# Graph stages of a two-layer network on one core: mask merging, relational scores, shifted scores, router logits and edge counts

### What does this kernel compute?

```python
# L0 graph attention: scores of each node, and a softmax over the edges into a node
e = leaky_relu(a1[src] + a2[dst], 0.2)
m = segment_max(e, dst); ee = exp(e - m[dst])
alpha = ee / segment_sum(ee, dst)[dst]
agg = segment_sum(alpha[:, :, None] * ft[src], dst)
...
# L0 mixture of experts: router over the normalized rows
logits = flat @ router_w.T          # 1250 x 768 by 768 x 8
probs = softmax(logits); top_w, top_i = top_k(probs, 2)
...
# L1 relational attention, run with 4 heads of 192 and then with 1 head of 768
xr = einsum('nd,rdf->rnf', x, W)    # three relations
qi = xr[etype, dst] @ q; kj = xr[etype, src] @ k
alpha = leaky_relu(qi + kj, 0.2); m = segment_max(alpha, dst)
e = exp(alpha - m[dst]); a = e / (segment_sum(e, dst)[dst] + 1e-16)
out = segment_sum(a[:, :, None] * xr[etype, src], dst) + b
```

### What does the change do?

The masks of row tile n are merged two key steps later than before, and those of the last two tiles in `project_gat`. The relational scores are computed with the score weights as the loaded (stationary) operand and 250 to 504 tokens streamed per matmul, then transposed back. The router's logits are computed in the same way, beside the layer norm ahead of the routing. The shifted scores are turned and written to a DRAM tensor of their own before the last four (in rg2 eight) value tiles of `greatest`, not at the start of `attend`. The counts are loaded there per row tile and unit on SyncE's queue, six steps ahead, and not in four pieces at the start. ScalarE makes the first expert's high part in place of GpSimd; GpSimd zeroes one padding column of rg2's operands. `attend_wide` has the same edits as `attend`, and `WideRelationValues` those of `RelationValues`.

```diff
+MERGED = NT - 2
...
-                if k % 3 == 1 and k > 1:
+                if k % 3 == 1 and 0 <= k // 3 - 1 < MERGED:
                     load_masks(k // 3 - 1)
             send_counts(KT // 3 - 1)
-            load_masks(KT // 3 - 1)
             sp.wait_ge(x_in, 48)
+            for i in range(2):
+                sp.wait_ge(far_out[i], KT // 2 * 32)
             for i in range(2):
                 sp.wait_ge(counts_out[i], KT // 6 * 32)
...
-                if k % 3 == 2 and k > 2:
-                    merge(k // 3 - 1)
-            merge(KT // 3 - 1)
-            dve.wait_ge(merged, KT // 3)
+                if k % 3 == 1 and k >= 7:
+                    merge(k // 3 - 2)
+            dve.wait_ge(merged, MERGED)
...
+            if other:
+                other.vector(dve)
...
+                if other:
+                    other.turn_weights(pe)
...
+                    if other and t >= 1:
+                        other.tensor(pe, t - 1, copied)
+                if other:
+                    other.tensor(pe, NT - 1, copied)
+                    other.finish(pe)
...
+            for i in range(MORE):
+                n = MERGED + i
+                for a, b in SPLIT:
+                    sp.dma_start(counts[i][a:b, :].bitcast(BF16).rearrange("d (r s) -> d r s", r=R),
+                                 g.far_dram[(n * TP + a) * R:(n * TP + b) * R, :].rearrange("(d r) s -> d r s", r=R)
+                                 ).then_inc(counts_in[i], 16)
             for t in range(NT):
-                if t >= 3:
+                i = MORE + t
+                if i >= 3:
+                    sp.wait_ge(merged, min(MORE, i - 2))
+                if i >= 3 + MORE:
                     sp.wait_ge(summed, t - 2)
                 for a, b in SPLIT:
-                    sp.dma_start(counts[t % 3][a:b, :], g.counts_dram[a:b, t, :]).then_inc(counts_in[t % 3], 16)
+                    sp.dma_start(counts[i % 3][a:b, :], g.counts_dram[a:b, t, :]).then_inc(counts_in[i % 3], 16)
...
+            for i in range(MORE):
+                n = MERGED + i
+                mask = counts[i][:, :].bitcast(BF16).rearrange("d (r s) -> d r s", r=R)
+                dve.wait_ge(counts_in[i], 32)
+                link(dve.tensor_tensor(g.far_u[:, n, :], mask[:, 0, :], mask[:, 1, :], op=ALU.min))
+                dve.tensor_tensor(g.far_u[:, n, :], g.far_u[:, n, :], mask[:, 2, :], op=ALU.min).then_inc(merged, 1)
             for t in range(NT):
-                dve.wait_ge(counts_in[t % 3], t // 3 * 32 + 32)
-                by_rel = counts[t % 3][:, :].rearrange("p (d r) -> p r d", r=R)
+                i = MORE + t
+                dve.wait_ge(counts_in[i % 3], i // 3 * 32 + 32)
+                by_rel = counts[i % 3][:, :].rearrange("p (d r) -> p r d", r=R)
                 link(dve.tensor_tensor(g.counts_u[:, t, :], by_rel[:, 0, :], by_rel[:, 1, :], op=ALU.add))
                 dve.tensor_tensor(g.counts_u[:, t, :], g.counts_u[:, t, :], by_rel[:, 2, :],
                                   op=ALU.add).then_inc(summed, 1)
                 dve.wait_ge(made, t + 1)
                 dve.tensor_copy(ks[:, t, :], score_ps[t % 2][0:TP, 0:H])
...
+        scoresT = s.sb(f"{tag}_rowsT", [2 * CH if score_of else CH, N])
+        rowsT = scoresT[0:CH, :]
...
+            pe.wait_ge(shift_ready, 1)
+            for t in range(NT):
+                last = pe.transpose(turn_ps[:, t // 4, (t % 4) * TP:(t % 4 + 1) * TP],
+                                    shifted[:, t, :, :].rearrange("p a c -> p (a c)"), g.ident[0:TP, 0:TP])
+            last.then_inc(shift_turned, 1)
+
+        def keep_shifted(act):
+
+            act.wait_ge(out_done, 16)
+            act.wait_ge(low_done, 1)
+            act.wait_ge(scored, 1)
+            act.wait_ge(shift_turned, 1)
+            for j, (t0, t1) in enumerate(groups):
+                act.activation(scoresT[:, t0 * TP:t1 * TP], turn_ps[:, j, 0:(t1 - t0) * TP], ACT.Copy
+                               ).then_inc(shift_copied, 1)
+
...
-                    out = score_ps[:, t * 2 * CH:(t + 1) * 2 * CH]
+                for j, (t0, t1) in enumerate(groups):
+                    out = turn_ps[:, j, 0:(t1 - t0) * STEP]
                     for c in range(KC):
                         if in_parts:
-                            last = three(pe, out, tile(c, t), [x[:, c, :] for x in weight_parts], c == 0, c == KC - 1)
+                            last = three(pe, out, [x[:, c, :] for x in weight_parts], tile(c, t0, t1),
+                                         c == 0, c == KC - 1)
                         else:
-                            last = pe.matmul(out, tile(c, t)[0], weights[:, c, :, :, :].rearrange("p i r h -> p (i r h)"),
-                                             start=(c == 0), stop=(c == KC - 1))
+                            last = pe.matmul(out, weights[:, c, :, :, :].rearrange("p i r h -> p (i r h)"),
+                                             tile(c, t0, t1)[0], start=(c == 0), stop=(c == KC - 1))
+                last.then_inc(turned, 1)
+
+                pe.wait_ge(copied, 3)
+                for t in range(NT):
+                    last = pe.transpose(score_ps[:, t * 2 * CH:(t + 1) * 2 * CH], scoresT[:, t * TP:(t + 1) * TP],
+                                        g.ident[0:2 * CH, 0:2 * CH])
                 last.then_inc(scored, 1)
-                pe.wait_ge(scores_out, 1)
-            for t in range(NT):
-                last = pe.transpose(turn_ps[:, t // 4, (t % 4) * TP:(t % 4 + 1) * TP], ks[:, t, :],
-                                    g.ident[0:TP, 0:TP])
-            last.then_inc(turned, 1)
+            else:
+                for t in range(NT):
+                    last = pe.transpose(turn_ps[:, t // 4, (t % 4) * TP:(t % 4 + 1) * TP], ks[:, t, :],
+                                        g.ident[0:TP, 0:TP])
+                last.then_inc(turned, 1)
...
             act.wait_ge(turned, 1)
-            act.activation(rowsT[:, 0:8 * TP].rearrange("p (a b) -> p a b", a=2), turn_ps[:, 0:2, 0:4 * TP],
-                           ACT.Copy).then_inc(copied, 1)
-            act.activation(rowsT[:, 8 * TP:N], turn_ps[:, 2, 0:2 * TP], ACT.Copy).then_inc(copied, 1)
-
+            for j, (t0, t1) in enumerate(groups):
+                act.activation(scoresT[:, t0 * TP:t1 * TP].rearrange("p (a b) -> p a b", b=TP),
+                               turn_ps[:, j, 0:(t1 - t0) * STEP].rearrange("p (a b) -> p a b", b=STEP)[:, :, 0:TP],
+                               ACT.Copy).then_inc(copied, 1)
+
+            if score_of:
+                act.wait_ge(scores_out, 1)
             act.activation(ks_low[:, :, :], ks[:, :, :], ACT.Copy, scale=0.2).then_inc(low_scaled, 1)
...
+            if score_of:
+                sp.wait_ge(shift_copied, 3)
+                sp.dma_start(g.shift_dram[0:2 * CH, :], scoresT[:, :]).then_inc(shift_out, 16)
+                sp.wait_ge(shift_out, 16)
...
+            dve.wait_ge(copied, 3)
+            dve.tensor_reduce(out=low[:, :], in_=rowsT, op=ALU.min, axis=AX_X).then_inc(low_done, 1)
             if score_of:
                 dve.wait_ge(scored, 1)
                 parts = score_ps[:, 0:NT * 2 * CH].rearrange("p (t i c) -> p t i c", i=2, c=CH)
-                dve.tensor_copy(qd[:, :, :], parts[:, :, 0, :])
-                dve.tensor_copy(ks[:, :, :], parts[:, :, 1, :]).then_inc(scores_out, 1)
-            dve.wait_ge(copied, 2)
-            dve.tensor_reduce(out=low[:, :], in_=rowsT[:, :], op=ALU.min, axis=AX_X).then_inc(low_done, 1)
+                dve.tensor_copy(qd[:, :, :], parts[:, :, 1, :])
+                dve.tensor_copy(ks[:, :, :], parts[:, :, 0, :]).then_inc(scores_out, 1)
...
+            dve.nop().then_inc(shift_ready, 1)
...
+            if n == R * NT - 4:
+                self.turn_late(pe)
...
-COUNT_PIECES = ((0, 1), (1, 3), (3, 6), (6, NT))
+COUNTS_AHEAD = 6
...
-        def load_counts(engine, k):
-            t0, t1 = COUNT_PIECES[k]
+        def load_counts(sp, i):
+
+            u, t = i // per_unit, i % per_unit // R
+            if i % R or u >= -(-NT // span):
+                return
+            k0, k1 = [units[u][1] * TP * R, min(units[u][1] + span, NT) * TP * R]
             for a, b in SPLIT:
-                engine.dma_start(counts_all[a:b, t0:t1, :], g.counts_dram[a:b, t0:t1, :]).then_inc(counts_in[k], 16)
+                sp.dma_start(counts_all[a:b, t, k0:k1], g.counts_dram[a:b, t, k0:k1]).then_inc(counts_in[t], 16)
...
-            for t in range(NT):
-                last = pe.transpose(turn_ps2[:, t // 4, (t % 4) * TP:(t % 4 + 1) * TP],
-                                    shifted[:, t, :, :].rearrange("p a c -> p (a c)"), g.ident[0:TP, 0:TP])
-            last.then_inc(turned, 1)
-            pe.wait_ge(copied, 2)
...
-            act.wait_ge(turned, 1)
-            act.activation(shiftedT[:, 0:8 * TP].rearrange("p (a b) -> p a b", a=2), turn_ps2[:, 0:2, 0:4 * TP],
-                           ACT.Copy).then_inc(copied, 1)
```

(152 more changed lines are left out.)

73 lines of the change are left out of this document (22 added, 51 removed).

### What did one profiled run look like?

How to read it: one execution, slowest core, us unless ns; L and a number is a source line. 1 busy time by engine, 2 the same in 40 slices (tenths; PEclk the granted TensorE clock), 3 DMA queues, 4 the chain that set the end, 5 groups by cost and what they waited for, 6 DMA issues and landing times. The chain is left out here.

```text
span 3492.8 us, 36157 instructions
## 1 busy us (share of the span) xinstructions
PE 2803.9 (80%) x12912; PEld 2116.2 (61%) x12913; DVE 2087.4 (60%) x3230; ACT 1289.4 (37%) x1718; POOL 313.8 (9%) x148
## 2 busy tenths in 40 slices
PE   7654793888845984997699997895999779998869
PEld 3433793233344983554699997895788645565554
DVE  6434698999943544891688894801676863114351
ACT  2343222988710001112588882212555610003210
POOL 0000000000025853000000000510000000000002
PEclk9876755999956995998899995997999879999959
DMA  2343643411006545533523221526332511000021
GB/s 73 89 117 93 174 150 118 170 44 45 15 28 188 194 140 161 201 106 118 142 79 100 78 79 53 193 91 173 118 91 91 166 39 55 27 27 1 1 80 45
DMA packets 166538, 344.98 MB, mean 99 GB/s; under 512 B 27602, under 2 KB 92344, under 8 KB 164872
## 3 DMA queue, kind: packets, MB, share of 16 engines
q1 hardware_dynamic: 120532, 236.69, 22.2%
q10 hardware_dynamic: 36892, 90.84, 8.0%
q0 software_dynamic: 8960, 15.41, 1.7%
HBM read 259.93 MB, written 82.91 MB: 98 GB/s over the span
## 5 line engine op out<-in xcount | busy, mean ns | idle before, releaser
L1184 PE MATMUL rg1a_acc<-rg1a_values,rg1a_high 125*125 125x193 f32 x2400 | 410.7, 335 | 65.6 <-DMA rg1a_values<-values_dram 40.5
L1184 PEld LDWEIGHTS rg1a_acc<-rg1a_values,rg1a_high 125*125 125x125 f32 x2400 | 405.6, 193 | 70.8 <-DMA rg1a_values<-values_dram 43.4
L1357 PE MATMUL gat_acc<-far_u,gat_ft 125*65 125x512 f32 x720 | 289.6, 545 | 74.7 <-DVE far_u L1421 74.3
L1233 DVE TENSOR_TENSOR rg1a_high<-rg1a_high,rg1a_lowb 125x625 f32<-125x625 f32 x240 | 194.3, 810 | 149.6 <-ACT rg1a_lowb L1209 132.3
L1357 PEld LDWEIGHTS gat_acc<-far_u,gat_ft 125*65 125x65 f32 x720 | 95.5, 144 | 265.0 <-issue 173.4
L1846 PE MATMUL rg2a_acc<-rg2a_value_part,rg2a_wts_part 125*125 125x512 f32 x600 | 208.2, 347 | 50.6 <-DVE rg2a_wts_part L1611 41.1
L980 PE MATMUL rg_out<-rg_w,rg_hT 128*125 128x384 f32 x720 | 233.9, 488 | 0.0
L1208 ACT ACTIVATE rg1a_high<-rg1a_rows,rg_ks 125x625 f32<-125x625 f32 x240 | 196.5, 819 | 86.8 <-PE rg1a_acc L1184 64.1
L342 PE MATMUL sums<-src_hot,key_hot 125*125 125x512 bf16 (+1 forms) x618 | 147.9, 376 | 94.6 <-DVE key_hot L286 92.7
L1847 PE MATMUL rg2a_acc<-rg2a_value_part,rg2a_wts_part 125*125 125x512 f32 x600 | 208.4, 347 | 0.0
L1848 PE MATMUL rg2a_acc<-rg2a_value_part,rg2a_wts_part 125*125 125x512 f32 x600 | 206.7, 344 | 0.0
(11 more groups left out here) (432 smaller groups left out, 5389.5 us busy)
## 6 DMA issues: line engine op xcount, KB each, us to landing
rg2a_values<-values_dram SPq DMA_DIRECT2D x90, 384.0 KB, 3.1
rg1a_values<-values_dram SPq DMA_DIRECT2D x240, 96.0 KB, 1.9
rg_mask<-far_dram SPq DMA_DIRECT2D x60, 312.5 KB, 3.3
moe_raw<-in_L_ffn_w SPq DMA_DIRECT2D x16, 1152.0 KB, 8.1
gat_rows<-rows_dram SPq DMA_DIRECT2D x12, 1250.0 KB, 6.0
rg1a_rows<-rows_dram SPq DMA_DIRECT2D x24, 625.0 KB, 7.1
relw_chunk<-in_L_gnn_W ACTq DMA_DIRECT2D x36, 384.0 KB, 3.2
sorted_dram<-gat_zeros SPq DMA_DIRECT2D x30, 384.0 KB, 11.0
```

The costliest lines, as they stand in the source:

```text
L1184: last = pe.matmul(tile_of(u, d), wts[i % HB][:, d * TP:(d + 1) * TP], stream[i % 4][:, :], start=first and d % per_bank == 0, stop=final, ...
L1233: dve.tensor_tensor(high[i % HB][:, 0:w], high[i % HB][:, 0:w], lowb[i % LB][:, 0:w], op=ALU.max).then_inc(max_done, 1)
L1357: last = pe.matmul(acc[h % 2][0:WIDTH, b, 0:c1 - c0], ft[:, t, h, :], wts[i % HB][:, c0:c1], start=(t == 0), stop=(t == NT - 1))
```

### How long did it take before?

| what | value |
|---|---|
| time, median of 3 runs | 3490.26 us (3484.83 to 3490.93) |
| time of the profiled execution | 3494.58 us |
| its span | 3492.8 us |
| TensorE matmul busy | 2803.9 us (80%) |
| VectorE busy | 2087.4 us (60%) |
| ScalarE busy | 1289.4 us (37%) |
| GpSimd busy | 313.8 us (9%) |

### What happened to the run time?

Faster: a run takes 5.3% less time than it did.

| | before | after |
|---|---|---|
| median of the runs | 3488.59 us (3484.83 to 3490.93, 4 runs) | 3304.26 us (3298.07 to 3308.76, 4 runs) |
| profiled execution, its span | 3494.58 us, 3492.8 us | 3298.07 us, 3296.3 us |

The ratio is 0.9471 (95% interval 0.9453 to 0.949): the change saves 184 us.

A forecast was written before the change was run, and what follows sets the result against it. The kernel was taken as a chain of stages, each counting by the wait that ends last in it. Masks 75, scores 25, router 20, shifted scores 20 and counts 15 us sum to 155 us: 3335 us, between 3295 and 3385.

The forecast's parts named there:

- counts: rg1a's value tiles: part of TensorE's 40.5 us wait comes from the big counts load at the start, now spread; 15 us saved.
- masks: Edge counting: merging two key steps later hides the loads; eight of ten VectorE stalls go nearly whole; 75 of 92.7 us saved.
- scores: rg1 and rg2 relational scores: loaded weights and streamed tokens shorten VectorE's 38.1 and 30.0 us waits; 25 us saved for both layers.
- shifted scores: Start of both attention stages: the write, transposes and copies go from ScalarE's 14.4 and 14.5 us waits, load stays; 20 us saved.
- router: Router's logits: the 25.5 us wait goes beside the layer norm, the turning back stays; 20 us saved.
- The way to the other side: Small counts loads delay value tiles, late turn holds TensorE, masks' stalls move to TensorE: about 3505 us; slower given chance 0.02.

### Why was the prediction right?

Forecast were 3335 us, 155 us saved, between 3295 and 3385 us. Measured were 3304.26 us, 184 us saved: direction and range hold, the sum was 29 us short. Of its five terms three came out larger (counts by 30 us, masks by 9, scores by 8) and two smaller (shifted scores by 18, router by 13). That these partly cancel, and the total stays near the forecast, is luck.

- **Masks: forecast 75 us, measured 84 us. This is the main cause, nearly half of the gain.** While the edges are counted VectorE sets the pace, and it stopped ten times for masks it had only just asked for, 92.7 us in all. With the masks part alone undone in the changed kernel the time was 3388.58 us, 84 us more, and VectorE waited 92.5 us again against 7.4. With all ten merges left in the counting stage, but two key steps late, the time was 3309.27 us, so the later place is the gain, and moving the last two merges is worth 5 us by the medians and 2.5 by the traces, within the scatter. The forecast took the wait for the time. Two more terms, of which it said nothing, nearly cancel: without the stalls TensorE's granted clock in the stage was 0.96 to 0.97 in place of 0.84 and VectorE waited 18 us less for its sums, but at the stage's end VectorE now waits 13.9 us, in place of 0.5, for the last counts to be made and stored.
- **Counts: forecast 15 us, measured 45 us. This term failed by its size.** It was read from TensorE's own wait for rg1a's value tiles, 40.5 us over the whole stage, of which "a part" was taken, and rg2a was left out. With the whole counts loaded at the start again the kernel took 3349.59 us. The first unit of rg1a took 85.2 us in place of 65.4, that of rg2a 158.3 in place of 135.8, and the starts of the two stages 7 and 4 us more: in rg1a some 4 us for ScalarE's issues ahead of its first exponential and 3 us for the later arrival of the shifted scores. Loading only the first unit's columns at the start, 3317.74 us, left no stall in the units and cost only at the starts.
- **Scores: forecast 25 us, measured 33 us.** With the tokens as the loaded operand again the kernel took 3337.53 us. Three sizes of the forecast were off. It took 6 us for rg1's 7,500 streamed columns, by 0.325 us for 384 columns; but a plain float32 product is recorded as two matmuls, as the values' 720 records for 360 products show, and the stream took 12.75 us. For rg2 it took at most 19 us, and the stream took 12.4. So the two streams came to the 25 us it had taken for both, by luck. And of the waits of 38.1 and 30.0 us that left 43 us, from which it took another 18 for the added turn and copy. These cost nothing on the path: from the end of the score matmuls to the first value matmul it took 2.6 us in rg1 before and after, and 11.4 and then 10.8 us in rg2. In the traces the two score stretches are 37 us shorter.
- **Shifted scores: forecast 20 us for the two starts, measured 2 us when undone alone (3306.02 us), within the scatter.** This is the step that was wrong in kind. The written and reloaded shifted scores did delay the starts, but the waits of 14.4 and 14.5 us also held the reload, which stays, and ScalarE's issue of the counts, 3 us in rg1a, which belongs to the counts' part. And the transposes and copies were not hidden: they went in front of value matmuls that leave TensorE no idle time, where some 4 us of the 10 won at the starts were paid back. The traces leave 6 us of gain, of which the timed runs show 2; the difference stays open.
- **Router: forecast 20 us, about 7 us seen.** It was not undone alone, so this is read from the stretches. The logits came 12.9 us earlier, less than the 25.5 us of the old wait, because the streams sit between the layer norm's transposes: those take 18.8 us from first to last in place of 10.0. Then the routing behind it took 6.1 us longer, because two of VectorE's instructions stood beside GpSimd's (below).
- **The way to the other side did not come.** It was that the small counts loads on SyncE's queue delay the value tiles, the late turn holds TensorE, and the masks' stalls only move to TensorE. TensorE's wait for the value tiles fell from 40.5 to 20.2 us, its idle time ahead of the counting matmuls from 94.6 to 26.5 us, and the late turn cost it some 4 us.

The parts undone one by one give 84 + 45 + 33 + 2 = 164 us by the medians; with the router's 7 us 171 of 184 us are accounted for. By the ratios to the kernel before the four are 82, 44, 31 and 0 us. The rest is not assigned; single executions of one kernel differ by up to 19 us, so such sums are no finer than that. The stretches of the two traces place all of their 196.5 us: counting and projection 86.5, router 6.8, scores 36.9, the way to the end of the first units of both attention stages 60.0, all others 6.3.

### What carries over to other kernels?

A load whose answer is used by the very next instruction of the pacing engine costs its whole latency each time, so ask for it where it becomes possible and use it a step or two later: here ten such waits were 84 us. Load what a stage needs in the order and amount in which it needs it: counts taken whole at the start held small, urgent value tiles back by some 20 us in each of two stages, and having them issued ahead of the first exponential cost 7 and 4 us more. When a stall goes, look for what ends the stage next: here a wait of 13.9 us at its end. Before moving work "behind" another stage, ask which engine bounds that stage: put in front of matmuls that fill TensorE, some 4 of the 10 us won were paid there.

### What did the runs show of the hardware?

**The granted clock went with the form of the matmuls.** Windows (us, length, busy time and instructions of TensorE's matmuls, its loads, VectorE, ScalarE and GpSimd, granted clock, DMA share, GB/s) of the kernel before over the three old score stretches (router, rg1, rg2), TensorE busy throughout:

```profile
1005.00:1030.00 25.00, 24.95 (x119) 24.95 (x120) 0.00 (x0) 0.00 (x0) 16.65 (x4) 0.50 0.23 85
1367.00:1390.00 23.00, 23.00 (x119) 23.00 (x119) 0.00 (x0) 0.00 (x0) 2.04 (x3) 0.54 0.74 279
2146.00:2183.00 37.00, 37.00 (x178) 37.00 (x178) 0.00 (x0) 0.00 (x0) 0.51 (x2) 0.50 0.31 109
```

and of the changed kernel over the two new ones:

```profile
1272.00:1284.00 12.00, 11.93 (x33) 3.41 (x34) 0.00 (x0) 0.00 (x0) 2.08 (x3) 1.00 0.93 347
2008.00:2019.00 11.00, 11.00 (x48) 4.31 (x47) 0.00 (x0) 0.00 (x0) 0.29 (x1) 0.82 1.00 363
```

and, with only the relational scores put back to the short form, over rg2's:

```profile
2021.00:2058.00 37.00, 37.00 (x178) 37.00 (x178) 0.00 (x0) 0.00 (x0) 0.11 (x1) 0.50 0.30 108
```

TensorE counts as busy for the whole of a stretch of 120 to 180 loads of 125 columns with 8, 24 or 6 streamed columns each, and was granted little more than half its clock (1.00 is 2.4 GHz, 0.50 the lower level, 1.2 GHz). In rg1's old stretch the clock fell on the way: 0.85 in the 12 us before it, 0.69 in its first 5 us, 0.50 from 1372 us to its end. Both forms enter rg2's stretch at 0.50, after 16 us in which TensorE was busy for 7.6; in the long streams it rose from 0.50 (2009 to 2011 us) over 0.77 to 1.00 (2013 to 2019 us), in the short form it stayed at 0.50 for 37 us. With the form alone put back the low clock came back too; what in the form does it, the runs don't show.

**A stall on VectorE also cost TensorE's clock.** With the same work in the counting stage the granted clock was 0.84 with the masks merged at once and 0.96 with them merged two key steps later, and TensorE's 956 matmuls took 190.8 and 176.7 us.

**VectorE stood still beside GpSimd.** Timeline of the changed kernel from 929 us, in the routing:

```profile
932.13 0.82 DVE L1906 TENSOR_TENSOR route_ties<-route_ties,route_before 125x640 f32<-125x640 f32 x1
932.51 10.92 POOL L1882 TENSOR_TENSOR moe_w<-moe_raw,moe_w 128x2304 fp32r<-128x2304 f32 x2 [1.78 <-ACT moe_w L1931]
932.99 5.55 DVE L1908 TENSOR_TENSOR route_pairs<-route_pairs,route_ties 125x640 f32<-125x640 f32 x1
938.57 0.82 DVE L1909 TENSOR_REDUCE moe_rank<-route_pairs 125x80 f32<-125x640 f32 x1
939.43 0.24 DVE L1910 TENSOR_REDUCE route_top<-route_logits 125x10 f32<-125x80 f32 x1
939.70 3.84 DVE L1911 TENSOR_TENSOR route_logits<-route_logits,route_top 125x80 f32<-125x80 f32 x1
```

The same instructions took 0.82 and 0.24 us in the kernel before, where one other, L1811, took 3.41 us beside GpSimd's; it took 0.82 us after the change. The two reductions, with one input, kept their time while GpSimd worked. The Trainium skill, in "SBUF — State Buffer", section "SBUF: two separate sides", says that VectorE's instructions with two inputs in SBUF and GpSimd's that read SBUF share one pair of ports, which whoever starts first holds for the whole instruction. The trace agrees: both long ones have two inputs and end about when one of GpSimd's two, 5.5 us each, does. So the change's move of a part to ScalarE shifted where the two meet and did not keep them apart.

**A DMA issue has a price on the issuing engine.** 18 issues took ScalarE 8.38 us, 0.47 us each, ahead of its first exponential.
